# An adaptive-LayerNorm block on one core: the up butterfly's two lowest stages in six VectorE operations, and a new order of the queues

### What is the reference?

```python
mod = (silu(c) @ wmod).reshape(4, 6, 1, 128)
sa, ca, ga, sb, cb, gb = (mod[:, i] for i in range(6))   # ga, gb: at least 0.25 in size
h = layernorm(x) * (1 + ca) + sa                  # x: 4 x 1024 x 128, float32
x = x + ga * attention(h)     # 16 heads of 8, linear attention with elu(.) + 1,
                              # output projection, residual with h, LayerNorm
h = layernorm(x) * (1 + cb) + sb
h = h @ W_exp + b_exp                             # 128 -> 512
h = butterfly(h, up_weights)                      # 9 stages of 2x2 mixes over 512
h = gelu(h + up_bias)
h = butterfly(h, down_weights)
return x + gb * (h @ W_con + b_con + down_bias)   # 512 -> 128
```

### What does the change do?

In each of the two stages a multiply of the first inputs (four tensor_scalar operations of 129 columns) and a multiply and add of the second inputs (four scalar_tensor_tensor operations of 129 columns) become two multiplies and an addition, three tensor_tensor operations of 516 columns, with inputs and weights repeated by zero-stride views. A product goes to a buffer of its own: `f2` in stage 0, and `f0`, no longer needed, in stage 1. The queues of all engines, the order of the transposes in their two banks and the order of the products in bank 5 are new as well. `mix0a` and `mix0b` stand before and behind phi(1) and save_wp(3) in VectorE's queue, where they stood behind divide(1) and attention_out(1); TensorE's `first_transposes` and ScalarE's `save_first`, which make `f0`, are earlier too. TensorE's and ScalarE's later queues (`up`, `gelu`, `down` and the transposes between them) are interleaved anew in the same manner; they are left out below. The arithmetic of everything else is unchanged.

```diff
-TRANSPOSES = ("n0 n1 n2 r n3 w n4 n5 q0 q1 d n6 n7 q2 b q3 f0 f1 q4 q5 f2 f3 q6 q7 f4 f5 f6 f7").split()
+TRANSPOSES = ("n0 n1 w n2 n3 r n4 n5 q0 n6 q1 d n7 q2 f0 q3 b q4 f1 q5 f2 q6 f3 q7 f4 f5 f6 f7").split()
-PRODUCTS = ("i0 i1 i2 wd i3 k0 m0 a0 a1 k1 q0 m1 a2 k2 wu a3 m2 k3 m3 a4 a5 a6 a7").split()
+PRODUCTS = ("i0 i1 i2 i3 wd k0 m0 a0 a1 k1 q0 m1 a2 k2 wu m2 a3 k3 a4 a5 m3 a6 a7").split()
...
             def mix0a():
                 dve.wait_ge(raw_in[0], RAW)
                 dve.wait_ge(tr_out, TR["w"] + 1)
-                for a in range(2):
-                    for o in range(2):
-                        ins = dve.tensor_scalar(f1[:, 2 * a + o, :], f0[:, 2 * a, :], w0[:, a, o, 0:1], None, ALU.mult)
+                low = f0[:, :, :].rearrange("p (a i) j -> p a i j", i=2)
+                for i, to in enumerate((f1, f2)):
+                    ins = dve.tensor_tensor(to[:, :, :].rearrange("p (a o) j -> p a o j", o=2),
+                                            low[:, :, i:i + 1, :].to_broadcast([P, 2, 2, D + 1]),
+                                            w0[:, :, :, i].unsqueeze(3).to_broadcast([P, 2, 2, D + 1]), ALU.mult)
                 ins.then_inc(mix_step, 1)
 
             def mix0b():
                 dve.wait_ge(mix_step, 1)
-                for a in range(2):
-                    for o in range(2):
-                        ins = dve.scalar_tensor_tensor(out=f1[:, 2 * a + o, :], in0=f0[:, 2 * a + 1, :],
-                                                       scalar=w0[:, a, o, 1:2], in1=f1[:, 2 * a + o, :], op0=ALU.mult,
-                                                       op1=ALU.add)
-                ins.then_inc(mix_step, 1)
+                dve.tensor_tensor(f1[:, :, :], f1[:, :, :], f2[:, :, :], ALU.add).then_inc(mix_step, 1)
 
             def mix1a():
                 dve.wait_ge(mix_step, 2)
-                for o in range(2):
-                    for l in range(2):
-                        ins = dve.tensor_scalar(f2[:, 2 * o + l, :], f1[:, l, :], w1[:, l, o, 0:1], None, ALU.mult)
+                for i, to in enumerate((f2, f0)):
+                    ins = dve.tensor_tensor(to[:, :, :].rearrange("p (o l) j -> p o l j", o=2),
+                                            f1[:, 2 * i:2 * i + 2, :].unsqueeze(1).to_broadcast([P, 2, 2, D + 1]),
+                                            w1[:, :, :, i].rearrange("p l o -> p o l").unsqueeze(3)
+                                            .to_broadcast([P, 2, 2, D + 1]), ALU.mult)
                 ins.then_inc(mix_step, 1)
 
             def mix1b():
                 dve.wait_ge(mix_step, 3)
-                for o in range(2):
-                    for l in range(2):
-                        ins = dve.scalar_tensor_tensor(out=f2[:, 2 * o + l, :], in0=f1[:, 2 + l, :],
-                                                       scalar=w1[:, l, o, 1:2], in1=f2[:, 2 * o + l, :], op0=ALU.mult,
-                                                       op1=ALU.add)
-                ins.then_inc(f2_ready, 1)
+                dve.tensor_tensor(f2[:, :, :], f2[:, :, :], f0[:, :, :], ALU.add).then_inc(f2_ready, 1)
...
             stats1(3)
-            save_wp(1)
             modulation2()
             gates()
+            save_wp(1)
+            stats1(4)
             save_ca()
             save_wp(2)
             phi(0)
-            stats1(4)
+            product_low(0)
+            mix0a()
             phi(1)
-            product_low(0)
             save_wp(3)
+            mix0b()
+            product_low(1)
+            save_kv(0)
             phi(2)
-            save_kv(0)
-            product_low(1)
             divisors(0)
             divide(0)
             divisors(1)
             divide(1)
-            mix0a()
             phi(3)
             attention_out(0)
+            stats2(0)
             product_top(1, r_dn)
-            stats2(0)
             attention_out(1)
-            mix0b()
+            phi(4)
             save_kv(1)
+            stats2(1)
             mix1a()
-            phi(4)
-            stats2(1)
             divisors(2)
+            phi(5)
+            residual(0)
+            divide(2)
             mix1b()
-            phi(5)
-            divide(2)
             product_top(0, r_up)
...
             qk_product(0, 0)
             qk_product(0, 1)
-            modulation2()
-            qk_product(1, 0)
+            first_transposes()
+            ca_rows()
             input_weights(2)
             transposes1(2)
-            wd_transpose()
+            qk_product(1, 0)
+            spread_low(0)
+            transposes1(3)
...
```

More of the change, by code:

```diff
@@ L544, in _ @@
             silu_copies()
+            input_scale(1)
             bias_one()
-            input_scale(1)
             input_scale(2)
+            input_scale(3)
             scale1(0)
-            input_scale(3)
             scale1(1)
@@ L554, in _ @@
             attention_diagonal()
+            scale1(4)
             scale_r(0)
@@ L558, in _ @@
             divisor(1)
-            scale1(4)
             scale_r(2)
@@ L563, in _ @@
             add_beta(2)
+            add_beta(3)
+            scale2(0)
             scale_r(3)
-            scale2(0)
             divisor(2)
+            scale2(1)
+            gated(0)
+            gated(1)
+            scale3(0)
             divisor(3)
-            gated(0)
-            scale2(1)
             mix1(0, q1)
@@ L573, in _ @@
             mix0(0, q1)
+            scale2(2)
+            divisor(4)
             mix0(1, q2)
-            scale3(0)
-            gated(1)
+            gated(2)
+            scale3(1)
             mixed0()
+            gate_w_down(0)
             scale_r(4)
-            gate_w_down(0)
-            scale3(1)
-            divisor(4)
             divisor(5)
-            scale2(2)
-            add_beta(3)
             scale2(3)
-            gated(2)
+            scale3(2)
+            scale_r(5)
             gated(3)
+            gate_w_down(1)
             divisor(6)
-            scale3(2)
+            divisor(7)
+            scale2(4)
+            add_beta(4)
+            gated(4)
+            add_beta(5)
             scale3(3)
-            scale_r(5)
-            add_beta(4)
-            divisor(7)
             scale_r(6)
-            scale2(4)
-            gate_w_down(1)
+            scale3(4)
+            add_beta(6)
+            gate_w_down(2)
             scale2(5)
-            gated(4)
+            scale2(6)
             gated(5)
-            add_beta(5)
-            scale3(4)
+            scale_r(7)
+            gated(6)
             scale3(5)
-            scale_r(7)
-            add_beta(6)
+            scale3(6)
+            scale2(7)
             add_beta(7)
[L606 to L609, removed]
             gated(7)
-            scale3(6)
             scale3(7)
@@ L744, in _ @@
             tanh_c()
-            save_biases()
             save_wT()
             norm1(0, 2)
+            save_biases()
             norm1(1, 2)
             save_n1T(0)
+            norm1(2, 0)
+            norm1(3, 0)
             save_n1T(1)
-            norm1(2, 0)
             clamp(0, 0)
             clamp(0, 1)
+            save_first()
             exps(0)
-            norm1(3, 0)
+            norm1(4, 0)
             save_n1T(2)
@@ L758, in _ @@
             clamp(1, 1)
+            save_n1T(3)
             exps(1)
+            norm1(5, 0)
             clamp(2, 0)
-            save_wdT()
             save_rows()
             clamp(2, 1)
+            save_wdT()
+            save_g(0)
             exps(2)
[L765 to L769, removed]
+            norm1(6, 0)
+            save_m(0)
+            save_n1T(4)
             clamp(3, 0)
+            save_n1T(5)
             clamp(3, 1)
-            save_n1T(4)
             exps(3)
-            save_n1T(5)
-            save_m(0)
             save_qT(0)
-            norm1(6, 0)
+            norm1(7, 0)
+            save_n1T(6)
+            clamp(4, 0)
             save_qT(1)
-            norm1(7, 0)
-            clamp(4, 0)
+            clamp(4, 1)
+            clamp(5, 0)
+            exps(4)
             save_g(1)
-            clamp(4, 1)
-            exps(4)
+            norm2(0)
+            clamp(5, 1)
             save_rT()
[L785 to L788, removed]
             exps(5)
-            save_q0()
             save_n1T(7)
             norm2(1)
+            clamp(6, 0)
+            save_q0()
+            clamp(6, 1)
             save_m(1)
-            clamp(6, 0)
-            clamp(6, 1)
+            exps(6)
             save_qT(2)
-            exps(6)
+            norm3(0)
             save_g(2)
@@ L800, in _ @@
             clamp(7, 1)
-            save_up_bias()
+            save_h3T(0)
             exps(7)
             gelu_table()
-            norm3(0)
+            save_w_up()
             save_qT(3)
-            save_w_up()
-            save_h3T(0)
+            save_m(2)
+            save_up_bias()
+            norm2(2)
             gelu(0, 0)
```

(204 more changed lines are left out.)

### What does the profiler show before the change?

How to read it: one execution, slowest core, us unless ns; L and a number is a source line. 1 busy time by engine, 2 the same in 40 slices (tenths; PEclk the granted TensorE clock), 3 DMA queues, 4 the chain that set the end, 5 groups by cost and what they waited for, 6 DMA issues and landing times.

```text
span 144.1 us, 2517 instructions
## 1 busy us (share of the span) xinstructions
PE 130.4 (91%) x756; PEld 101.1 (70%) x756; DVE 102.1 (71%) x343; ACT 97.2 (67%) x194; POOL 98.0 (68%) x143
## 2 busy tenths in 40 slices
PE   3989989998659399997999999999999999999991
PEld 3659868895555178986759769649697387847880
DVE  4879699589999998889899797886919476100101
ACT  4056985979927534969598797779585988564130
POOL 7785775489928733999899889998896978200000
PEclk9999999999999956999999999999999999999999
DMA  4777002250000000000000100100022000120011
GB/s 141 242 276 190 14 11 80 65 162 2 0 5 0 0 0 2 0 0 5 0 0 0 73 5 0 73 2 0 2 74 76 0 0 0 73 77 0 18 55 73
DMA packets 7324, 6.46 MB, mean 45 GB/s; under 512 B 2654, under 2 KB 4876, under 8 KB 7312
## 3 DMA queue, kind: packets, MB, share of 16 engines
q1 hardware_dynamic: 7160, 6.18, 13.3%
q10 hardware_dynamic: 152, 0.13, 0.3%
HBM read 4.21 MB, written 2.11 MB: 44 GB/s over the span
## 4 chain that ended last, share of the span: by engine, by line
PE 73%; DVE 15%; ACT 6%; issue 3%; DMA 1%; DVEq 0%; ACTq 0%
PE bank L1325 21%; PE bank L1307 19%; PE bank L1187 7%; PE bank L1287 3%; DVE f L1059 3%; PE bank L1295 3%; PE bank L1231 2%; PE bank L1252 2%; DVE wmod_s L1043 2%; DVE qk L897 2%; PE bank L1199 2%; PE bank L1335 2%; PE bank L1321 2%; ACT e L644 1%; PE bank L1176 1%
## 5 line engine op out<-in xcount | busy, mean ns | idle before, releaser
L1325 PEld LDWEIGHTS bank<-w_down_g,act 128*128 128x128 f32 x256 | 30.3, 192 | 4.2 <-issue 4.0
L1325 PE MATMUL bank<-w_down_g,act 128*128 128x128 f32 x256 | 32.2, 278 | 0.0
L694 ACT ACTIVATE act<-bank,b_up 128x512 f32<-128x512 f32 x32 | 21.3, 686 | 13.6 <-PE bank L1307 13.4
L1307 PE MATMUL bank<-h3T,w_up 128*128 128x512 f32 x64 | 29.5, 593 | 0.0
L968 DVE TENSOR_TENSOR x<-bank,x 128x512 f32<-128x512 f32 x8 | 5.5, 689 | 22.3 <-PE bank L1325 22.3
L1307 PEld LDWEIGHTS bank<-h3T,w_up 128*128 128x128 f32 x64 | 11.2, 191 | 9.6 <-issue 9.1
L1187 PE MATMUL bank<-wp,hT 128*128 128x256 f32 x48 | 14.0, 431 | 2.8 <-DVE qk L897 2.8
L638 ACT ACTIVATE e<-bank,one 128x512 f32<-128x512 f32 x16 | 10.6, 683 | 7.1 <-PE bank L1187 7.1
L663 ACT ACTIVATE nh<-hs,nb,rs 128x128 f32<-128x128 f32 x32 | 13.2, 484 | 1.0 <-POOL nb L458 0.9
L415 POOL TENSOR_TENSOR n<-n,rep 128x512 f32<-128x512 f32 x8 | 10.2, 1272 | 5.3 <-PE bank L1199 5.3
L675 ACT ACTIVATE n<-x,nb,rs 128x128 f32<-128x128 f32 x32 | 13.0, 481 | 0.8 <-POOL nb L466 0.7
(11 more groups left out here) (155 smaller groups left out, 268.2 us busy)
## 6 DMA issues: line engine op xcount, KB each, us to landing
x<-L_attn_input_tensor_dram SPq DMA_DIRECT2D x8, 256.0 KB, 4.7
out_dram<-x SPq DMA_DIRECT2D x8, 256.0 KB, 2.0
rep<-rows_dram SPq DMA_DIRECT2D x4, 192.0 KB, 3.4
wmod_s<-in_L_wmod_dram SPq DMA_DIRECT2D x1, 256.0 KB, 3.0
q<-in_L_ffn_W_exp_dram SPq DMA_DIRECT2D x1, 256.0 KB, 3.1
wcon_s<-in_L_ffn_W_con_dram SPq DMA_DIRECT2D x1, 256.0 KB, 2.8
wmod_s<-in_L_wmod_dram ACTq DMA_DIRECT2D x1, 128.0 KB, 2.7
q<-in_L_attn_Wq_dram SPq DMA_DIRECT2D x1, 64.0 KB, 2.5
```

What stands on the lines that cost most here:

```text
L694: sc_e.activation(act[:, g % 2, c, :], bank[2 + u % 3][:, :], ACT.Gelu, bias=b_up[:, c:c + 1]).then_inc(gelu_done, 1)
L1307: pe.matmul(bank[2 + u % 3][:, :], w_up[:, c, :], h3T[:, g % 2, :], start=True, stop=True).then_inc(up_mm, 1)
L1325: ins = pe.matmul(to[:, t * P:(t + 1) * P], act[:, g % 2, c, t * P:(t + 1) * P], w_down_g[:, g // 2, c, :], start=False, stop=(c == CH - 1 ...
```

### What were the times without the change?

| what | value |
|---|---|
| time, median of 3 runs (lowest, highest) | 146.71 us (145.63, 148.31) |
| the profiled execution: its time, its span | 145.96 us, 144.1 us |
| TensorE (PE) busy | 130.4 us, 91% |
| VectorE (DVE) busy | 102.1 us, 71% |
| ScalarE (ACT) busy | 97.2 us, 67% |
| GpSimd (POOL) busy | 98.0 us, 68% |
| chain that ended last | PE 73%, DVE 15%, ACT 6%, issue 3%, DMA 1% |

### What was expected?

VectorE was taken to decide when TensorE may go on from 35 to 50 us. Of TensorE's 5.3 us idle and about 3 us lost at low clock, roughly half, 4 us, should return: 142.5 us, between 138.5 and 147.

### Faster or slower?

New time over old: 0.9654, so faster.

The changed kernel took 141.05 us (140.76 to 141.46), the kernel before 146.39 us beside it (145.63 to 148.31): a ratio of 0.9654, with a 95% interval of 0.9599 to 0.9708. The profiled execution took 140.76 us.

What follows compares the result with a forecast made beforehand.

Steps and rivals of the forecast that it cites:

- The reason given for the long multiplies: Mixing multiplies on VectorE, 35 to 50 us: the extra microsecond read as a wait for a running GpSimd operation.
- the waits of the six: New mixing operations on VectorE: 4.1 us if free, three held up by 1 us, about 7.1 us instead of 10.1.
- the split of the gain: Mixing on VectorE: 3 us saved by the six operations; besides, two of four stages move before phi(1), partly paid there.
- Roughly half of 8 us, 4 us: TensorE from 35 us: 5.3 us idle and about 3 us lost at the low clock, roughly half expected back.
- The later stretches: After the crowded stretch: bound by TensorE, so the new order should move them little.
- The way to a slower kernel: Mixing: all six wait for GpSimd, nothing saved, phi(1) and later products delayed, end at 150 us; slower by over 2% 0.11.

### Why was the prediction right, and which of its terms were off?

**The main cause.** The kernel became faster because the multiplies of the two mixing stages no longer wait for GpSimd's long elementwise operations, and no longer stand, lengthened by that wait, ahead of the bank-emptying `phi` that TensorE waits for: up to 75 us TensorE waited 5.6 us for `phi` before the change, and no such wait is listed after it. The places of the mixing in the queues decide, more than the number or the width of its operations. With the sixteen old operations put back into the new order the kernel took 141.71 us (ratio to before 0.971, that of the change 0.9654, with overlapping intervals). With the six new operations in the old order it took 144.45 us (0.9871). With the old operations, in the old order, and nothing but three GpSimd additions moved away from the first multiplies, 143.61 us (0.9817). And with the whole change but both stages, and two of GpSimd's operations, back in their old places the gain was gone: 147.04 us (1.0027, 0.9989 to 1.0065).

The wait in the first stage is thus worth 1.8% by itself in the old order. How the rest of the 3.5% divides was not separated: the wait in the second stage, the first stage's own time leaving the crowded stretch, and other moves, such as a product of queries and reciprocal divisors that took 1.72 us beside GpSimd and takes 0.69 us in the new order.

**The reason given for the long multiplies was right.** The prediction read 1.3 us for a multiply of 129 columns, against 0.28 us for the fastest of its kind, as a wait for a running GpSimd operation. With three GpSimd additions moved away from the first four multiplies, these took 0.28 us each, and the other four, still beside GpSimd, 1.30 us. A wide multiply took 1.76 us beside the additions and 0.69 us free.

The Trainium skill states the rule in "SBUF — State Buffer", under "SBUF: two separate sides": VectorE and GpSimd share one pair of SBUF ports; a VectorE operation needs it in a two-port mode, or with two SBUF inputs against a GpSimd operation that reads SBUF, and whichever starts first has it for its whole instruction. The wide multiplies have two SBUF inputs. The 1.76 us against 0.69 us beside GpSimd's additions agree, and so do the additions themselves, three of which took 5.08 us beside wide multiplies and 4.16 beside narrow ones.

**The term that missed: the waits of the six.** The prediction let three of the six be held up by 1 us, 7.1 us for the mixing and 3 us of VectorE saved. None was held up: the six took 4.1 us, against 10.1 us before, so 6 us were saved. The three waits were a guess: the prediction did not say which GpSimd operations the new queues set beside the six. In the changed kernel stage 0 falls beside short operations and a pause of GpSimd, and stage 1 beside a power and a short operation. Wrong, too, was the split of the gain: the saving was booked to the wider operations, with the earlier place as a bonus. In their old places, the wider operations took 8.4 us where the sixteen took 10.1, and brought 1.3% of the time.

**What reached the end.** Roughly half of 8 us, 4 us, was expected back; the medians differ by 5.3 us. That the forecast of 142.5 us came this near the 141.05 us is in part luck: the 4 us were not worked out from the 3 us of VectorE saved, which was half of the true saving. The 8 us were TensorE's 5.3 us of idle time from 35 to 50 us and some 3 us at the low clock behind it. The idle time went almost wholly, 5.31 to 0.13 us. The granted clock was 0.58 in the mean from 50 to 58 us, between the levels of 2.4 and 1.2 GHz, behind a wait of 2.6 us for VectorE that ended at 50.5 us; it is 1.00 there after the change. Of that about 2.8 us can be read off: a group of 48 query and key products took 14.0 and now 12.0 us, the eight products of `q0_product` (a product of the down weights) 1.9 and now 1.1. But TensorE idles for 1.2 us more from 50 to 58 us, waiting for ScalarE and VectorE, and for 0.5 us more from 58 to 71; that the slow stretch had hidden these waits before is likely, but not shown. TensorE's whole busy time fell by only 1.2 us, since other groups grew (the products of the input weights from 4.0 to 4.8 us).

**The later stretches did not move, as said.** From 71 to 118 us TensorE is busy for 47.00 of 47 us before and after the change.

**The way to a slower kernel did not come.** In it all six were to wait and the early ones to delay phi(1), the emptying of the second group's banks. phi(1) did come late, at 26.27 us instead of 22.32, but not for the mixing: with stage 0 alone put back it started at 26.27 us as well, and both times it had waited for ScalarE. TensorE had other work in the new order: it is busy for 10.00 us from 20 to 30 us before and after the change.

### What carries over to other kernels?

When a VectorE operation takes a microsecond more in one place than in another, look at what GpSimd runs beside it before making it wider or fewer: moving three GpSimd additions gave 1.8% with no instruction changed, rewriting sixteen operations as six in place 1.3%, and in the new order the sixteen were as good as the six within what is measured. Put SBUF-to-SBUF work of VectorE beside GpSimd's powers and short operations or in its idle time, and the transfers out of the matmul banks beside its long ones: in the changed kernel the two operations of phi(3) took 1.28 us in the middle of four GpSimd additions, and those of phi(0), beside short ones, 1.29 us. And ask which `phi` stands behind the operation in the queue: its wait counts where TensorE waits for the next one.

### What was not expected of the hardware?

A power on GpSimd did not hold VectorE up as an addition or a product did. In the kernel before, VectorE's product of queries and reciprocal divisors, with both inputs in SBUF, ran for 0.69 us at 32.38 us, wholly inside this power of GpSimd's timeline:

```profile
31.97 1.68 POOL L440 TENSOR_TENSOR rs<-ve,power 128x8 f32<-128x8 f32 x1
```

The same operation of the next group took 1.72 us beside GpSimd's multiplication at 34.18 us. By the rule that the Trainium skill gives in "SBUF — State Buffer", under "SBUF: two separate sides", the power would have the ports for its whole instruction and the product would end after 33.65 us; here the measurement decides, as far as the recorded span of the power can be trusted. The power can pay instead: the one beside the two wide stage-1 multiplies of the changed kernel took 1.41 us, and 1.04 us with the sixteen narrow operations in the same order.

The wait goes both ways, and small operations pay as well. In the changed kernel the two stage-0 multiplies from 24.20 us are followed on GpSimd's timeline by

```profile
24.30 0.66 POOL L442 TENSOR_TENSOR mr<-mv,rs 128x8 f32<-128x8 f32 x1
25.05 0.52 POOL L444 TENSOR_SCALAR nb<-mr 128x8 f32<-128x8 f32 x1
```

The same two operations took 0.20 us each when stage 0 alone was put back in its old place, with no such multiply beside them. The wide multiplies therefore have a price that their own duration doesn't show, 0.8 us of GpSimd here, in a stretch in which TensorE had no idle time.
